# Order of the transposed scores and the values in the head loop of an attention layer

### What is the reference?

```python
def _L0_attn_ref(x, Wq, Wk, Wv, Wo):          # x: layernormed, [4, 256, 256]; H, D = 16, 16
    q = heads(jnp.einsum('bse,fe->bsf', x, Wq))
    k = heads(jnp.einsum('bse,fe->bsf', x, Wk))
    v = heads(jnp.einsum('bse,fe->bsf', x, Wv))
    scale = 1.0 / jnp.sqrt(jnp.float32(D))
    scores = jnp.einsum('bhsd,bhtd->bhst', q, k) * scale
    weights = jax.nn.softmax(scores, axis=-1)
    attn = jnp.einsum('bhst,bhtd->bhsd', weights, v)
    attn = attn.transpose(0, 2, 1, 3).reshape(B, S, E)
    return jnp.einsum('bse,fe->bsf', attn, Wo)
...
x = x + _L0_attn_ref(_layernorm(x), ...)      # then cross attention (quantised), sparse FFN,
                                              # state space layer, context attention, experts
```

### Which lines change?

In each round of the head loop TensorE issues the first pair of transposed scores of group g ahead of the values of group g - 1, where they stood behind them. On ScalarE the copy `keep_outT(g - 1)` stands behind the first two exponentials of the group, where it stood ahead of them. The fillers ahead of `values` in the three rounds are 1, 1 and 1, where they were 1, 1 and 3.

```diff
@@ TensorE, in: for g in range(1, G)
                 if g + 1 < G:
                     scores(GH * g + 4)
                     scores(GH * g + 5)
+                scoresT(g, 0)
                 if g == 1:
                     eng.wait_ge(v_sb, 1)
-                values(g - 1, (1, 1, 3)[g - 1])
-                scoresT(g, 0)
+                values(g - 1, 1)
                 if g + 1 < G:
                     scores(GH * g + 6)
                     scores(GH * g + 7)
@@ ScalarE, in: for g in range(1, G)
-                keep_outT(g - 1)
                 exps(g, 0)
                 exps(g, 1)
+                keep_outT(g - 1)
                 exps(g, 2)
                 exps(g, 3)
```

### What does the profiler show before the change?

One profiled execution on the slowest core, in us unless ns is written; L12 is line 12 of the kernel. 1 busy time (PEld: TensorE's weight loads), 2 busy tenths in 40 slices (PEclk: granted clock), 3 DMA queues, 4 the chain that ended last, 5 costly groups with the idle time before them and its releaser, 6 DMA issues. The chain is left out here.

```text
span 199.4 us, 3577 instructions; the slowest of 8 cores (196.9 to 199.4 us)
## 1 busy us (share of the span) xinstructions
PE 179.8 (90%) x1271; PEld 156.0 (78%) x1271; DVE 150.1 (75%) x345; ACT 112.5 (56%) x244; POOL 59.8 (30%) x69
## 2 busy tenths in 40 slices
PE   7799999996798979999699888989899989999994
PEld 7576656675787869978574778889899869999993
DVE  2539678186866854897876999999999477998932
ACT  2245877892535615440186898894970049776430
POOL 2420056524001110001220089978996210000000
PEclk9999999999799978999999999999999999999999
DMA  5999999991000000000000050000150994000000
GB/s 121 267 335 321 334 320 336 338 323 83 2 0 0 3 0 0 0 0 3 0 2 0 7 209 2 0 5 0 30 207 3 351 281 158 3 0 0 0 3 26
DMA packets 4801, 20.31 MB, mean 102 GB/s; under 512 B 928, under 2 KB 1584, under 8 KB 3120
## 3 DMA queue, kind: packets, MB, share of 16 engines
q1 hardware_dynamic: 4784, 20.08, 30.8%
HBM read 19.94 MB, written 0.14 MB: 101 GB/s over the span
## 5 line engine op out<-in xcount | busy, mean ns | idle before, releaser
L1530 DVE TENSOR_TENSOR_SCAN m_h<-m_decay,m_u 128x256 f32<-128x256 f32 x64 | 37.5, 659 | 0.0
L1410 ACT ACTIVATE m_decay<-m_deltaT,m_A 128x256 f32<-128x256 f32 x64 | 26.6, 498 | 1.9 <-DVE m_h L1530 1.9
L1272 PE MATMUL m_u<-m_b_diag,m_dxT 128*128 128x256 f32 x128 | 19.3, 293 | 3.2 <-DVE m_dxT L1495 2.1
L213 DVE TENSOR_TENSOR experts_low<-experts,experts_high 128x768 fp32r<-128x768 f32 (+1 forms) x24 | 20.6, 894 | 0.0
L1272 PEld LDWEIGHTS m_u<-m_b_diag,m_dxT 128*128 128x128 f32 x128 | 16.2, 189 | 5.2 <-DVE m_h L1530 3.3
L1193 POOL TENSOR_TENSOR m_h<-m_h,m_C 128x512 f32<-128x512 f32 x15 | 19.1, 1286 | 3.7 <-DVE m_h L1530 3.7
L206 ACT ACTIVATE experts_high<-experts 128x768 fp32r<-128x768 f32 (+1 forms) x27 | 19.8, 788 | 0.0
L1287 PE MATMUL m_y<-m_h,identity 128*128 128x128 f32 x128 | 16.7, 276 | 0.1
L1287 PEld LDWEIGHTS m_y<-m_h,identity 128*128 128x128 f32 x128 | 15.4, 192 | 0.3 <-POOL m_h L1193 0.3
L1783 DVE SCALAR_TENSOR_TENSOR e_act<-e_up,e_share,e_silu 128x96 f32<-128x96 f32 (+2 forms) x34 | 8.9, 319 | 4.7 <-ACT e_silu L1720 2.3
L576 ACT ACTIVATE a_probsT<-a_scoresT 128x512 f32<-128x512 f32 x16 | 8.7, 595 | 2.6 <-PE a_scoresT L382 2.5
(11 more groups left out here) (359 smaller groups left out, 496.3 us busy)
## 6 DMA issues: line engine op xcount, KB each, us to landing
experts<-in_experts SPq DMA_DIRECT2D x9, 1152.0 KB, 14.7
f_gate<-in_f_gate SPq DMA_DIRECT2D x1, 1024.0 KB, 9.8
f_up<-in_f_up SPq DMA_DIRECT2D x1, 1024.0 KB, 12.8
f_down<-in_f_down SPq DMA_DIRECT2D x1, 1024.0 KB, 15.1
m_C<-c_scratch SPq DMA_DIRECT2D x1, 1024.0 KB, 6.2
wq<-in_wq SPq DMA_DIRECT2D x1, 512.0 KB, 7.2
wk<-in_wk SPq DMA_DIRECT2D x1, 512.0 KB, 8.1
m_in<-in_m_in SPq DMA_DIRECT2D x1, 512.0 KB, 15.8
```

The source lines that it names most:

```text
L213: eng.tensor_tensor(low[:, at], whole[:, at], high[:, at].bitcast(F32), ALU.subtract).then_inc({"dve": self.low_dve_r, "pool": self.low_po ...
L1272: mm = eng.matmul(U[k % 2][:, t * TB * NN:(t + 1) * TB * NN], dxT[:, e, t, a, :], M[:, q, t, :, :], start=(a == 0), stop=(a == 1))
L1410: op = eng.activation(dec[:, k % ND, n, :], delta[:, e, :], ACT.Exp, scale=A[:, at:at + 1])
L1530: op = eng.tensor_tensor_scan(hb[k % NB][:, n, :], dec[:, k % ND, n, :], ins[:, n, :], 0.0, ALU.mult, ALU.add)
```

### How long did it take before?

| | before |
|---|---|
| time, median of 3 runs | 203.64 us (202.18 to 204.37) |
| the profiled execution's own time | 201.19 us |
| its span, slowest core (core 1) | 199.4 us |
| spans of all cores | 196.9 to 199.4 us |
| mean granted clock of the cores | 0.981 to 1.0 |
| busy: TensorE / VectorE / ScalarE / GpSimd | 179.8 / 150.1 / 112.5 / 59.8 us |
| mean of one row-max reduction (L500) | 687 ns |
| mean of one exponential (L576) | 595 ns |

### What did the forecast say?

The prediction took the head loop to be bound by a chain across engines, where late values delay the next round. Losses of 0.6, 0.7 and 0.2 us summed to +1.5 us, 205.1 us, range 203.2 to 206.9.

### What happened to the run time?

Slower: a run takes 1.8% more time than it did.

| | before | after |
|---|---|---|
| time, median | 203.38 us (202.18 to 204.37, 4 runs) | 207.09 us (204.90 to 208.67, 4 runs) |
| ratio of times | | 1.0175, 95% interval 1.0110 to 1.0239 |
| the profiled execution's own time | 201.19 us | 204.90 us |
| its span, slowest core | 199.4 us (core 1) | 203.1 us (core 0) |
| spans of all cores | 196.9 to 199.4 us | 199.5 to 203.1 us |

The changed kernel is slower by 1.75%, which is 3.6 us, and by 3.7 us between the medians. Ratios are taken from fast runs alone and medians from all runs, and since in most runs of the first four experiments whole pairs of neighbouring cores sat at a mean clock of about 0.9, in six of seven runs of the kernel before too, these experiments are judged by single cores, with such pairs left out.

A forecast was written before the change was run, and what follows sets the result against it.

The forecast's parts named there:

- within 1%: Whole kernel: the time stays within 1% of the kernel before, chance 0.60; slower by over 1% had 0.32.
- What bounds a round: Head loop: the next turning waits for VectorE's row maxima, whose plain scores follow the values; round 2's values end 0.90 us later.
- Terms of the schedule: Head loop: losses of 0.6 us in round 1, 0.7 us in round 2 and 0.2 us in the last round.
- The 0.2 us taken off: Round 2: an estimated saving because plain scores no longer share TensorE with transposed ones, leaving a loss of 0.7 us.
- the stages behind attention: Behind the head loop: these stages follow in series and pass its delay on; no size of their own.
- The strongest way to the other side: Head loop: exponentials, values and transposed scores pace rounds; two shrink about 0.7 us each, 202.2 us; faster by over 1%: 0.08.
- The sum of the three terms: Whole kernel: 0.6 + 0.7 + 0.2 = +1.5 us from the three rounds, giving 205.1 us.

The follow-up runs named there:

- the first four experiments: Old order with new fillers, 209.54 us; changed kernel with old fillers, 211.11; without the filler ahead of values in rounds 1 and 2, 212.14; with ScalarE's old order, 210.82.

### Why was the prediction right on the schedule and wrong on the time?

Forecast was 205.1 us, +1.5 us, in a range of 203.2 to 206.9 us, with "within 1%" as the likeliest class. Measured was 207.09 us, +3.7 us between the medians, and a ratio of 1.0175, which is 3.6 us. A reading below is the mean granted clock of one core in one run.

**The main cause.** The changed order makes the values on TensorE start late in every round, and that has two costs. One is the schedule: +1.39 us from the first round to the output product, on seven of eight cores. The other is TensorE's clock, to which most of the remaining 2.2 us is put down. On the slowest core of the profiled execution the granted clock fell to 0.5 (1.2 GHz) in the last round of the head loop, and that alone took 1.5 us more. Since the slowest of eight cores sets the time, one core with such a fall is enough. The other three runs of the changed kernel have no trace; their slowest cores read 0.946, 0.946 and 0.950, and the two cores that read 0.941 and 0.942 in a traced execution of the new order had both spent 17 us of the loop and what follows it at 0.5.

**What bounds a round: right.** The prediction said that the next round waits for VectorE's row maxima, which wait for plain scores behind the values, so that late values make a late round. In the second round the values came 2.09 us after the turning of the maxima instead of 1.22 us, and the round took 4.97 us instead of 4.41 us. Taking the one filler out ahead of the values in the changed kernel moved them 0.4 us forward and shortened the two rounds by 0.42 and 0.22 us.

**Terms of the schedule: each off, the sum right by luck.** Forecast 0.6, 0.7 and 0.2 us for the three rounds, in all 1.5 us. Measured 0.41 us in round 1 (5.14 for 4.73 us), 0.56 us in round 2 and 0.41 us from the last turning of the maxima to the output product, in all 1.39 us: two terms were too large and one too small. The 0.2 us taken off because the plain scores no longer share TensorE with the turned ones had no row behind it and was too little: from the values to the next turning the second round takes 2.88 us now and 3.19 us before, 0.31 us less. That the stages behind attention pass the delay on was right: from the output product to the end the slowest cores took 156.7 us and before 156.6 us.

**Fewer fillers and ScalarE's order: no part in the loss.** With the new fillers in the old order none of 30 readings lay below 0.98, and the median span of a core was 198.2 us, before 198.1 us. In the new order the two fillers fewer even shorten the way from the first round to the output product, from 21.79 to 21.35 us, so the order alone costs 1.83 us of schedule. With ScalarE's old order put back, that way stayed at 21.36 us.

**The strongest way to the other side: wrong.** Exponentials were to pace the rounds, so that two rounds shrink by 0.7 us. No round shrank. The two first exponentials do start earlier, 2.07 us after the turning of the maxima (29.89 us) instead of 2.99 us (30.54 us), but the turning that ends the round waits for VectorE's row maxima.

**The step that failed.** The sum of the three terms, +1.5 us, was taken as the change of the time: it has no term for TensorE's clock in the longer rounds, and gives no reason for leaving it out. The kernel before had shown no loss there, with mean clocks of 0.981 to 1.0. What the runs showed in its place: in kernels of the old order at their old pace, 0 of 138 readings lay below 0.98; in the four with the new order and no added fillers, 40 of 100 did, or 25 of 84 without cores 0 to 3 of the changed kernel, which also lost clock outside the loop. With the old fillers put back into the new order, two cores sat at 0.50 from about 29 to 46 us, and one needed 28.1 us for what took 21.8 us at full clock. The kernel before with its rounds stretched on VectorE by 0.6 us, order untouched, also fell in the loop on 4 of 8 cores and took 3.5 us more for a schedule that is 1.2 us longer. With fillers in the gaps of the new order no core fell in the loop, and the kernel took about 2 us more for a schedule that is 2.0 us longer. So the new order itself is not needed for a loss of clock: a round in which the same products are spread over more time is enough, and the filled kernel points to the gaps. The Trainium skill (TensorE: Matmul & The Clock Gate, Part 1) says that activity releases the throttle on TensorE's clock. The runs agree: with the gaps filled the clock stayed at 1.0 in the loop on all eight cores, where unfilled rounds fell to 0.5 on one to four of eight.

**What stays open.** The split of the 2.2 us is not settled. In the profiled execution of the changed kernel only core 0 fell in the loop, and cores 0 to 3 also had a clock of 0.81 at about 15 to 22 us and 84 to 94 us, outside the changed code. No run shows whether the kernel before had these spells beside it: its four timed runs (202.18 to 204.37 us) are all slower than its profiled execution (201.19 us). Falls to 0.5 behind attention, between 50 and 85 us, came 6 and 3 times in the profiles of the two kernels at the old pace and 5 to 10 times in the six with longer rounds; one profile of each cannot tell whether they come with the longer rounds. Nor do the runs show what decides which core falls: with the old fillers in the new order, a core that fell and one that did not had TensorE busy for 2.78 and 2.79 of the 3 us before 29 us, both at full clock. That filled gaps keep the clock was measured on another chip than three of the four unfilled kernels of the new order; the chip of the changed kernel itself is not on record.

### What carries over to other kernels?

In a loop bound by waits across engines, ask of a reorder first what now stands ahead of the instruction that the next round waits for: here 0.9 us of waiting and turned scores ahead of the values cost about 0.4 and 0.6 us in two rounds. Then ask how full TensorE remains: if the round grows and its products do not, count a fall of the clock among the risks, here 1.5 us for a short one and 6 us for a long one on the core that had it, and widen the range upwards, since the time is that of the slowest core. Judge such a change by each core's clock and span, not by the one profile.

### What was not expected of the hardware?

- One fall of the clock can last much longer than another: core 0 of the changed kernel was at 0.5 from 34.9 to 38.3 us, core 0 of the kernel with the old fillers put back from 29.6 to 46.7 us, and the two kernels differ by two fillers.
- The view of busy time hides it: in the kernel with the old fillers put back, from 32 to 35 us, TensorE was busy for 3.00 of 3.00 us with 21 products at a clock of 0.50, and on another core for 2.43 us with 24 at full clock.
- Cores of one execution differ: of eight cores with that same program two lost 6 us in the loop and two lost nothing in the whole span (clock 1.000, 198.7 us).
